# Second choices counted upwards from each expert's origin, and a reordered linear block

**Trace summary.** The page is one execution under the profiler, slowest core; times in us unless marked ns, Lnnn a source line. Parts: engine busy times, 40 slices in busy tenths (PEclk is TensorE's granted clock), DMA queues, the critical chain, the costliest instruction groups (busy, mean ns, idle before and its releaser), DMA issues. The chain is left out here.

```text
span 1649.2 us, 21506 instructions
## 1 busy us (share of the span) xinstructions
PE 1350.8 (82%) x7462; PEld 765.3 (46%) x7462; DVE 1241.1 (75%) x1956; ACT 980.7 (59%) x1842; POOL 619.2 (38%) x638
## 2 busy tenths in 40 slices
PE   5798889888888888888899999999999776108970
PEld 4122222222222222222489888888989566106750
DVE  5887888788888888887679789789776345607964
ACT  2147888787887888787765555555555452304652
POOL 4423002310041002224356546556655222562562
PEclk8569999999999999999999999999999777558995
DMA  3110111121111312000000000000000300114116
GB/s 112 53 37 20 59 42 43 40 86 47 48 48 46 99 60 60 21 1 2 1 0 1 1 1 1 1 1 1 1 1 1 106 13 18 36 51 132 41 42 156
DMA packets 65710, 63.01 MB, mean 38 GB/s; under 512 B 8578, under 2 KB 57186, under 8 KB 65218
## 3 DMA queue, kind: packets, MB, share of 16 engines
q1 hardware_dynamic: 60177, 51.74, 10.9%
q0 software_dynamic: 4096, 8.92, 1.6%
q10 hardware_dynamic: 1329, 0.98, 0.2%
HBM read 35.01 MB, written 26.21 MB: 37 GB/s over the span
## 5 line engine op out<-in xcount | busy, mean ns | idle before, releaser
L496 DVE TENSOR_REDUCE row_max<-psum 128x1 f32<-128x1024 f32 x512 | 603.2, 1219 | 108.3 <-PE psum L489 96.9
L789 ACT ACTIVATE prob<-psum 128x512 f32<-128x512 f32 x1024 | 532.5, 610 | 148.8 <-PE psum L1119 148.4
L489 PE MATMUL psum<-k_ops,q_ops 48*128 48x512 bf16 x1024 | 350.8, 405 | 12.5 <-DVE row_max L496 9.4
L1119 PE MATMUL psum<-q_ops,k_ops 51*128 51x512 bf16 x1024 | 305.2, 386 | 48.7 <-ACT prob L789 32.9
L113 POOL TENSOR_TENSOR act_low<-acts,act_high 128x512 fp32r<-128x512 f32 (+1 forms) x200 | 260.9, 1305 | 202.4 <-ACT act_high L1392 202.3
L1150 PE MATMUL psum<-prob,v_ops 128*32 128x512 f32 x2048 | 273.6, 606 | 23.3 <-ACT oT L753 22.6
L1119 PEld LDWEIGHTS psum<-q_ops,k_ops 51*128 51x128 bf16 x1024 | 74.8, 94 | 369.4 <-ACT prob L789 269.6
L1386 ACT ACTIVATE gated<-psum 128x512 f32<-128x512 f32 (+1 forms) x200 | 119.4, 597 | 170.2 <-PE psum L109 168.7
L1473 DVE TENSOR_TENSOR prod<-gated,psum 128x512 f32<-128x512 f32 x176 | 120.7, 686 | 71.9 <-PE psum L109 41.4
L1392 ACT ACTIVATE act_high<-acts 128x512 fp32r<-128x512 f32 (+1 forms) x200 | 125.0, 625 | 36.2 <-DVE acts L1476 35.7
L1476 DVE TENSOR_TENSOR acts<-prod,psum 128x512 f32<-128x512 f32 x176 | 120.9, 687 | 6.1
(11 more groups left out here) (350 smaller groups left out, 2237.5 us busy)
## 6 DMA issues: line engine op xcount, KB each, us to landing
slots<-zeros SPq DMA_DIRECT2D x8, 576.0 KB, 5.0
slots_raw<-slots SPq DMA_DIRECT2D x8, 576.0 KB, 7.8
choice_outs<-zeros SPq DMA_DIRECT2D x8, 512.0 KB, 7.6
expert_raw<-in_w_dram SPq DMA_DIRECT2D x16, 256.0 KB, 5.7
got<-choice_outs SPq DMA_DIRECT2D x8, 512.0 KB, 7.2
k_ops<-k_parts SPq DMA_DIRECT2D x31, 96.0 KB
q_ops<-q_parts SPq DMA_DIRECT2D x31, 96.0 KB
q_parts<-partq SPq DMA_DIRECT2D x18, 128.0 KB
```

The lines of the kernel that those rows point to most:

```text
L489: last = pe.matmul(wide_bank(m)[:, c, :], q_ops[u % BUFFERS][rows, p, n * P:(n + 1) * P], k_ops[u % BUFFERS][rows, p, c * BANK:(c + 1) * B ...
L496: dve.tensor_reduce(rows[:, column(i):column(i) + 1], wide_bank(m).rearrange("p a n -> p (a n)"), axis=AX, op=ALU.max).then_inc(S["a_freed ...
L789: act.activation(prob[k % PROBS][:, h, :], ps[:, score_bank(use), :], ACT.Exp).then_inc(S["a_exp"], 1)
L1119: pe.matmul(ps[:, score_bank(use), :], k_ops[u % BUFFERS][rows, p, n * P:(n + 1) * P], q_ops[u % BUFFERS][rows, p, c * BANK:(c + 1) * BANK ...
```

**Old kernel.**

| | us |
|---|---|
| median of 3 runs | 1650.15 (1649.28 to 1650.55) |
| the profiled execution's own time | 1651.03 |
| its span | 1649.2 |
| PE / DVE / ACT / POOL busy | 1350.8 / 1241.1 / 980.7 / 619.2 |
| linear block starts (first row norm on ACT) | 1289.0 |
| slots read back (first DMA on SP's queue) | 1483.0 |

**Task.**

```python
# layer 1 attention, per batch
scores = einsum('btd,bsd->bts', q, k) * scale * decay ** max(s - t - 1, 0) * (s > t)
x = x + ga * (einsum('bts,bsd->btd', scores, v) @ Wo.T * out_scale)
# layer 1 experts: T = 4096 tokens, E = 8, K = 2, cap = 1024 slots per expert
scores = softmax(xt @ wg); gates_k, idx_k = top_k(scores, K); gates_k /= gates_k.sum()
m = one_hot(idx_k).transpose(1, 0, 2).reshape(K * T, E)    # all first choices, then all second ones
loc = ((cumsum(m, axis=0) - 1) * m).sum(-1)                # place of a choice in its expert
valid = loc < cap
disp[idx_k, min(loc, cap - 1)] += xt * valid
out = relu(disp @ w1 + b1) @ w2 + b2
y = sum over k of gates_k * valid * out[idx_k, loc]
```

**Change tried.** Every expert's area in DRAM now has 2 x 1024 + 2 rows around an origin. First choices are placed downwards from the origin, second ones upwards, so neither needs to know the other's count. Both are found, counted and placed in the same batch, and 16 rows' tiles are sent after each batch. At the end one product gives the totals of first choices. From them comes each expert's window of 1024 rows, which SP loads into registers and reads back from a computed address, and the validity of each choice. The area to be zeroed in attention doubles. In the linear block the order of PE, ACT and DVE is rearranged, `qT_end` moves from GpSimd to DVE, and the splitting of the expert weights moves into the block. The normed, transposed and scaled rows of batch 0 (`turned_rows(B, c)`) and `vo_gated` are made in FFN0.

```diff
+        AREA = 2 * ROOM + 2
+        slots_dram = nc.dram_tensor("slots", [E1 * AREA, ROW], F32, kind="Internal").ap()
...
+                            for above in range(2):
+                                first = e * AREA + 1 + above * ROOM
+                                other(slots_dram[first:first + ROOM].rearrange("(n p) d -> p n d", p=P), zeros[:])
...
+            vo_gated = ga0_rows
...
+            SECOND_AT, FIRST_ROWS_AT = 8, (33, 35)
...
+                if b + 1 == B:
+                    found += [("rows", B, c) for c in range(2) if at == FIRST_ROWS_AT[c]]
...
+                        if b + 1 == B:
+                            for c in range(2):
+                                if at == FIRST_ROWS_AT[c]:
+                                    turned_rows(B, c)
...
+                    pool.tensor_scalar(vo_gated[:], mod1_rows[:, :, 2, :], out_scale[:], None, ALU.mult).then_inc(S["f_vo"], 1)
+                    pool.wait_ge(S["f_vo"], 1)
+                    pool.tensor_tensor(vo_gated[:], vo_gated[:], vo_w[:].unsqueeze(1).to_broadcast([P, B, P]), ALU.mult)
...
+                        dve.wait_ge(S["f_xT"], 2 * (B - 1))
+                        for n in range(NT):
+                            if n % 2 == 0:
+                                yield
+                            dve.tensor_scalar(xn[:, n, :], x_all[:, n, :], mv1[0][:, n, 0:1], root1[0][:, 6, n:n + 1],
+                                              ALU.subtract, ALU.mult).then_inc(S["f_xn"], 1)
...
-                in_turn = [("xT1", 0), ("qT", 0), ("vals", 0), ("turned1", 0), ("xT1", 1)]
+                NOT_READ = {"xT1": 1}
+                in_turn = [("qT", 0), ("turned1", 0), ("vals", 0), ("near", 0), ("pairs", 0), ("xT1", 1)]
                 for b in range(B + 1):
-                    in_turn += [("near", b), ("pairs", b)] if b < B else []
-                    in_turn += [("xT2", b - 1), ("logits", b - 1)] if b else []
+                    in_turn += [("xT2", b - 1), ("logits", b - 1), ("turned2", b - 1)] if b else []
                     in_turn += [("y", b)] if b < B else []
-                    in_turn += [("turned2", b - 1)] if b else []
-                    in_turn += [(w, b + 1) for w in ("qT", "vals", "turned1")] if b + 1 < B else []
                     in_turn += [("counts", b - 1)] if b else []
+                    in_turn += [(w, b + 1) for w in ("qT", "turned1", "vals", "near", "pairs")] if b + 1 < B else []
                     in_turn += [("xT1", b + 2)] if b + 2 < B else []
+                in_turn += [("totals", 0)]
...
+                        sp.wait_ge(S["l_window"], 1)
+                        for e in range(E1):
+                            window_first.append(sp.value_load(window_u[0:1, e:e + 1], min_val=e * AREA + 1, max_val=e * AREA + 1 + ROOM))
...
                         def counts_of(b):
                             pe.wait_ge(S["l_chosen"], b + 1)
...
+                            pe.wait_ge(S["l_setup"], 1)
+                            for k in range(K):
+                                out = flat("counts", b)[:, k * NT * E1:(k + 1) * NT * E1].rearrange("p (e n) -> p e n", n=NT)
+                                pe.matmul(out, own_tile[:, k, :], choice[:, b, k], start=True, stop=False)
+                                last = pe.matmul(out, up_to[:, k, :], through[b % 2][:, k], start=False, stop=not b)
+                                if b:
+                                    last = pe.matmul(out, up_to[:, k, :], taken[:, b, k].unsqueeze(2).to_broadcast([P, E1, NT]),
+                                                     start=False, stop=True)
+                            last.then_inc(S["l_counts"], 1)
...
+                        first_rows(1)
+                        qT_copy(0)
+                        start_rows(0)
+                        vals_copy(0)
+                        first_rows(2)
                         hT1_of(1)
...
+                        first_rows(3)
+                        for b in range(B):
                             if b + 1 < B:
...
+                                qT_copy(b + 1)
+                                start_rows(b + 1)
+                            deviation(b)
+                            if b + 1 < B:
+                                vals_copy(b + 1)
+                            second_rows(b)
                             if b + 2 < B:
...
                                 hT1_of(b + 2)
+                            hT2_of(b)
+                            rows_copy(b)
+                        act.wait_ge(expert_weights, 16 * (2 + 2 * E1))
+                        for e in range(E1):
+                            act.activation(w_high[:, e], w_raw[:, e], ACT.Copy).then_inc(S["l_w_high"], 1)
...
+                        def for_outputs(b):
...
+                            if b:
+                                dve.wait_ge(S["l_y"], b)
+                            tt(tiles(qT_end[:]), tiles(qT[b % 2][:]), over_tiles(end_powers[:]), ALU.mult).then_inc(S["l_end"], 1)
+                            dve.wait_ge(S["l_near"], b + 1)
+                            tt(near[:], tiled("near", b), over_tiles(mask[:]), ALU.mult).then_inc(S["l_near_sb"], 1)
+                            dve.wait_ge(S["l_pairs"], b + 1)
...
+                        def choices(b):
+                            now = tiles_of(b)
                             dve.wait_ge(S["l_logits"], b + 1)
...
+                            choice_of = [choice[:, b, k].rearrange("p e n -> p n e") for k in range(K)]
+                            choose(logit[:, now, :], best[:, 0, now], choice_of[0])
+                            link(dve.scalar_tensor_tensor(others[:], choice_of[0], -1e30, logit[:, now, :], ALU.mult, ALU.add))
+                            choose(others[:], best[:, 1, now], choice_of[1])
+                            whole = lambda ap: ap.rearrange("p k e n -> p (k e n)")
+                            dve.tensor_tensor_scan(whole(through[b % 2][:]), fresh[:], whole(choice[:, b]), 0.0, ALU.mult, ALU.add) \
+                                .then_inc(S["l_chosen"], 1)
+                            dve.wait_ge(S["l_chosen"], b + 1)
+                            total = tt(taken[:, b + 1], taken[:, b], through[b % 2][:, :, :, NT - 1], ALU.add)
+                            if b + 1 < B:
+                                link(total)
+                            else:
+                                total.then_inc(S["l_chosen"], 1)
+                        def places(b):
                             dve.wait_ge(S["l_counts"], b + 1)
...
+                            ts(ahead1[:].rearrange("p k e n -> p (k e n)"), flat("counts", b)[:, 0:K * NT * E1], float(ROOM), float(-ROOM),
+                               ALU.min, ALU.max).then_inc(S["l_counts_sb"], 1)
                             dve.wait_ge(S["l_counts_sb"], b + 1)
...
+                            link(tt(place[:], ahead1[:], origin[:].unsqueeze(3).to_broadcast([P, K, E1, NT]), ALU.add))
+                            link(tt(place[:], place[:], choice[:, b], ALU.mult))
+                            link(dve.tensor_reduce(slot[:, :, tiles_of(b)], place[:].rearrange("p k e n -> p k n e"), axis=AX, op=ALU.add))
+                            dve.tensor_copy(to_slot[:, :, tiles_of(b)], slot[:, :, tiles_of(b)]).then_inc(S["l_placed"], 1)
...
+                        for_outputs(0)
+                        last_norm()
+                        for b in range(B):
+                            outputs(b)
                             if b:
...
+                                places(b - 1)
+                            variance2(b)
+                            inverse2(b)
+                            if b + 1 < B:
+                                for_outputs(b + 1)
+                            if b == 0:
+                                dve.wait_ge(S["l_setup"], 1)
+                            choices(b)
+                        places(B - 1)
...
+                        dve.wait_ge(S["l_totals"], 1)
+                        link(ts(firsts[:], flat("totals", 0)[:, 0:E1], float(ROOM), None, ALU.min))
+                        link(tt(window[:], origin[:, 1], firsts[:], ALU.subtract))
+                        dve.tensor_copy(window_u[:], window[:]).then_inc(S["l_window"], 1)
...
+                        tt(ratio[:], best[:, 1, :], best[:, 0, :], ALU.subtract).then_inc(S["l_ratio"], 1)
...
+                        for e in range(E1):
+                            dve.wait_ge(S["l_w_high"], e + 1)
+                            minus_high(dve, w_low[:, e], w_raw[:, e], w_high[:, e]).then_inc(S["l_w_low"], 1)
...
-                        pool.wait_ge(S["t_first"], 1)
-                        for n in range((B - 1) * NT, TILES):
-                            send(pool, to_slot_first, n, S["t_last_sent"])
-                        pool.wait_ge(S["t_placed"], 1)
-                        for n in range(TILES):
-                            if n % ((B - 1) * NT) == 0:
```

(135 more changed lines are left out.)

269 lines of the change are left out of this document (73 added, 196 removed).

**After the run.** The edit saved 3.2% of the run time.

| | us | ratio to before, 95% interval |
|---|---|---|
| before, median of 4 runs | 1650.35 (1649.28 to 1651.22) | |
| changed kernel, median of 4 runs | 1596.11 (1592.61 to 1603.28) | 0.9677 (0.9637 to 0.9717) |
| its profiled execution: own time / span | 1592.61 / 1590.8 | |

The kernel became 3.2% faster. In the profiled execution nothing outside the stretch between 1289 and 1483 us moved by a microsecond: FFN0's last addition to `x_all` starts at 1288.1 us (1287.2 before), and from the experts' first slots on ACT to the end it is 161.1 us (160.9 before).

A forecast was written before the change was run, and what follows sets the result against it. The linear block was taken as a chain through all engines, its tail bounded by GpSimd's sends. Savings of 36 + 6.5 + 10 less 1.5 made 51 us, so 1599 us was forecast, range 1584 to 1614.

The forecast's parts named there:

- The predicted 51 us: Whole saving, in and around the linear block: 36 + 6.5 + 10 - 1.5 us.
- Behind the last `y` 36 us go, 88.3 to 52.5: Linear block's tail, last `y` addition to slot reads: only 32 sends of batches 2 and 3 can remain, saving 36 us.
- 39 + 4 said: Within that tail: 31 send intervals of 1.26 us (39 us), plus about 4 us for sends slowed by weight splitting.
- The path through batch 3's norm, logits, choices and sends is about as long: End of the linear block: this path comes out about as long as the tail's 52.5 us.
- 6.5 us ahead of the first product of the block: Start of the linear block: making batch 0's rows in FFN0 removes what stands there, 1289.0 to 1295.5, 6.5 us.
- The 1 to 2 us charged to FFN0: In FFN0: 8 more transposes cost 1 to 2 us.
- 22 to 23.5 us a batch for 26.3, worth 10 us: Linear block's batch period: new order, with DVE's longer choices, shortens it from 26.3 to 22 to 23.5, giving 10 us.
- The strongest way to the other side, all 64 sends slowed to 1.97 us: GpSimd's sends beside DVE's work need 145 us, reads start near 1485, kernel takes 1652 us; slower given 0.03.

**Why the prediction was right, and which terms of it were off.**

The main cause. Before the change 32 sends of second choices stood behind everything on GpSimd, 1.26 us each, because a second choice's place needed the count of all first choices. Counting upwards from an origin removes that need, and the sends of the first three batches run under the linear block. With all 32 put back behind batch 3, and nothing else changed, the kernel takes 1627.5 us instead of 1595.4: 32 of the 57 us that the change brings in that comparison (1652.1 to 1595.4). The second cause is the new order of work on TensorE, ACT and DVE in the linear block: with the old order alone put back the kernel takes 1613.1 us, 18 more. With the first row norm and transposes of batch 0 alone made in the block again, and not in FFN0, it takes 1598.4 us, 3 more. All three parts undone together give 1647.9, 52.5 more, about the sum of the single ones (32.2 + 17.8 + 3.0 = 53.0). So the parts add up, and about 5 us of the gain belong to what that kernel still shares with the changed one.

The predicted 51 us were a sum of three stretches, and here they are as the trace of before and those of two executions of the changed kernel (1592.6 us, the faster, and 1598.8 us) have them:

| stretch | predicted, us | faster execution | slower execution |
|---|---|---|---|
| from the start of the last `y` addition to the reads of the slots | 36 | 33.1 | 32.8 |
| from the first `y` to the last, three batches | 10 | 16.3 | 13.5 |
| up to the first `y` (6.5 less 1.5 for FFN0) | 5 | 9.5 | 6.3 |
| sum | 51 | 58.9 | 52.5 |

The sums are those of the unrounded times. The medians differ by 54.2 us (1650.35 to 1596.11). The mechanism was as forecast, but that the time came within 3 us of the forecast 1599 is partly luck: the first stretch was put too high and the other two too low. Point by point:

- *Behind the last `y` 36 us go, 88.3 to 52.5.* Right in kind, slightly too much: from the start of the last addition to the first read of the slots it is now 55.2 us (1368.9 to 1424.1), 33.1 us less. Two pieces were well sized: batch 2's places 2.7 us after the addition begins (3 said), 42.6 us from its first send to batch 3's last (39 + 4 said). Mis-sized was the last piece: the read starts 8.9 us after the last send begins, not 6.5. And 1.0 us was left out, since GpSimd was still at batch 1's last send when batch 2's places came.
- *The path through batch 3's norm, logits, choices and sends is about as long.* Right. Batch 3's places came at 1392.0 and GpSimd began on them at 1392.8. With no second choices sent at all the kernel still takes 1580.9 us, only 14.4 less.
- *6.5 us ahead of the first product of the block.* The trace shows them: the product starts with the block, at 1289.9, and 6.5 us later where the rows are made in the block. For the whole kernel the medians showed 3.0 us, with a spread of 8 to 11 us among the changed kernel's own runs, so its worth at the end stays open. The 1 to 2 us charged to FFN0 can't be read either: two kernels that are the same up to there ended it 3.9 us apart.
- *Nothing was put down for the way from that product to the first `y`.* It took 20.2 us before (1295.5 to 1315.7), 16.3 in the faster execution and 18.2 in the slower. In the faster one the granted clock of TensorE from 1289 to 1295 us was 1.00, the upper level of 2.4 GHz, and the first product took 1.95 us. In the slower one and before it was 0.50, the level of 1.2 GHz, and the product took 3.75 and 3.78 us. The other 2 us weren't taken apart.
- *22 to 23.5 us a batch for 26.3, worth 10 us.* This term was too small. A batch takes 20.9 us in one profiled execution and 21.8 in the other, worth 16.3 and 13.5. What was missed is the wait between a batch's `y` and its second row norm.

In each of the first three batches, take the time from the start of the `y` addition to the start of the second row norm on ACT. It was 11.9, 12.8 and 11.5 us before, and is 6.6, 6.7 and 6.7 now, in all 16.3 us less. From there to the next `y` the three batches take 42.8 us in both kernels (45.6 in the slower execution). So all that the period gained lies in this wait. Two things made it long. On ACT the first row norm and `hT` of a later batch stood ahead of the second row norm. On DVE the counting and placing of the batch before stood ahead of the inverse and the shift that the norm needs. Batch 1 in the kernel before, DVE and then ACT:

```profile
1340.59 1.22 DVE L1871 TENSOR_TENSOR x_all<-x_all,psum 128x1024 f32<-128x1024 f32 x1 [3.34 <-PE psum L1702]
...
1350.71 0.17 DVE L1603 CAST to_slot_first<-clipped 128x8 uint32<-128x8 f32 x1
...
1351.82 0.17 DVE L270 SCALAR_TENSOR_TENSOR shift<-mv,root 128x8 f32<-128x8 f32 x1
```

```profile
1346.88 0.21 ACT L1759 ACTIVATE root<-root 128x8 f32<-128x8 f32 x1
1346.98 3.18 ACT L1753 ACTIVATE rows_n<-x_all,shift,root 128x128 f32<-128x128 f32 x8
1352.29 1.20 ACT L1765 ACTIVATE hT<-psum,mod_cols 128x1024 f32<-128x1024 f32 x1 [2.12 <-PE psum L1666]
1353.39 3.18 ACT L1753 ACTIVATE rows_n<-x_all,shift,root 128x128 f32<-128x128 f32 x8
```

And batch 2 in the changed kernel:

```profile
1348.53 1.22 DVE L1876 TENSOR_TENSOR x_all<-x_all,psum 128x1024 f32<-128x1024 f32 x1 [1.71 <-PE psum L1692]
...
1354.99 0.17 DVE L274 SCALAR_TENSOR_TENSOR shift<-mv,root 128x8 f32<-128x8 f32 x1
```

```profile
1353.70 0.21 ACT L1788 ACTIVATE root<-root 128x8 f32<-128x8 f32 x1 [1.25 <-DVE root L270]
1353.82 1.01 ACT L1783 ACTIVATE vals<-psum 128x1024 f32<-128x1024 f32 x1
1355.19 3.19 ACT L1746 ACTIVATE rows_n<-x_all,shift,root 128x128 f32<-128x128 f32 x8 [0.37 <-DVE shift L274]
```

The 25 instructions of DVE that count and place stood between variance and inverse, 1345.9 to 1350.9. They are 5 now, take 1.6 us and stand ahead of the statistics. Of the 16.3 us, 9.9 are the shift ready sooner, and 6.4 are ACT free when it is ready: before, ACT came to it 5.1 us late in batch 0, 1.4 in batch 1 and not late in batch 2. The shorter counting alone did not shorten the period: with the old order put back and the short counting kept, the shift of batch 1 was ready after 8.0 us instead of 11.4, but ACT came to it 4.8 us late, and a batch took 25.9 us again. The orders on TensorE, ACT and DVE were put back together, so their shares are read from the traces alone.

- *The strongest way to the other side, all 64 sends slowed to 1.97 us.* It didn't come. The 64 sends took 1.03 us on average; those near 1.97 are the few beside the splitting of the expert weights on DVE (float32 subtraction of two operands in SBUF, 128x1024, 8 instructions, 9.17 us), as before. The Trainium skill, page "SBUF — State Buffer", section "SBUF: two separate sides", says that DVE and GpSimd share a port pair, and that a DVE instruction with two SBUF inputs can lock it, but only against a GpSimd operation that reads SBUF. A send takes its row numbers from `to_slot` in SBUF; that this read is what waits, no run here shows. The trace agrees as to which instructions of DVE slow a send: besides those, a send of 1.55 us began at 1335.17 while DVE multiplied `qT_end` from two operands in SBUF (1334.67, 1.22 us), and the send beside an addition to `x_all` of the same size, which reads PSUM (1368.92), took 0.96.

The last 5 us go with the shorter counting: with sends, order and first rows all as before, batch 3's places are known 22.8 us after the last `y` begins to be added instead of 28.1 us. This is read from the two traces; no run took the counting apart. The two numbers agree with the 5 us by which that kernel was faster than before (ratio 0.9968, 0.9953 to 0.9983), but other things differ between the two as well: its reads start 8.9 us behind the last send and those of before 6.5, and its last addition in FFN0 started 3.1 us later than that of before.

**What to carry to other kernels.**

Where a place depends on a total that is known only at the end, give each class its own direction from a fixed origin, write at once, and choose the window when the total is known; it moved 24 of 32 indirect writes of 1.26 us each from the tail to where their engine was idle. Before counting the gain of covered work, lay its length beside the period of the chain that is to cover it: 16 sends took 20.2 us and a batch 20.4. So, by estimate, a shorter period of the block alone would leave the queue of sends where it is. And with half of the sends left out the last places were known only 0.8 us sooner; most of the 14.4 us that this gave came from the 8 sends less behind them. In an in-order queue, look at what stands between an instruction's input and the instruction: preparing a later batch there made this one wait up to 5.1 us on ACT, and counting the batch before delayed it on DVE. Taking away one of the two leaves the other.

**What was not expected of the hardware.**

- The changed kernel spreads more than the one before: eight executions lie between 1590.7 and 1603.3 us, 21 of before between 1649.2 and 1655.2. In the two that were profiled the difference of 6.2 us in span is there when batch 3's places are known (1392.0 against 1398.2) and goes with the granted clock of TensorE in the block, 0.88 and 0.92 against 0.81 and 0.85 in its first two stretches of about 41 us. The block's first product right behind FFN0 took 1.95 us in one and 3.75 in the other: from 1289 to 1295 us the granted clock was 1.00 in the one and 0.50 in the other, the level of 2.4 GHz and that of 1.2. A difference of one or two us in such a kernel can't be read from one execution each.
- Reading the slots from an address in a register costs nothing on SP's queue (8 reads in 11.98 us, 11.88 before), but the first read starts 8.9 us behind the start of the last send, and 6.5 us in the kernel before. Counted from the end of the last send it is 8.0 and 5.5 us. The register is not the reason by itself: the kernel without second choices' sends also reads from registers, and its first read starts 5.4 us behind the end of its last send (7.3 behind its start). What fills the 2.5 us in the kernels with 64 sends was not isolated.
